# Column sums spread over the second half of a step, and another order of the second norm's end, in a fused graph network on one core

## The edit

VectorE takes the column sums one tile further ahead, `cols(t + 3)`, in two halves behind `head_low` and `gelu_low(t, 5)` in place of `cols(t + 2)` at the step's start. `norm2_end` stands behind `gelu_low(t, 3)` in every step; before it stood behind `gelu_low(t, 4)` in layers 1 and 2 and ahead of `gelu_low(t, 3)` in the last. GpSimd runs `gain2` ahead of `gain1` in every step; before it did so in the last layer alone. TensorE's `spread` and ScalarE's `bend` of tile t+2 stand behind block 1 in place of block 2.

```diff
@@ GpSimd, step
+                if there(t - 1):
+                    gain2(t - 1, layer(t - 1))
+                if there(t + 1):
+                    gain1(t + 1, layer(t + 1), 1 - own)
                 if ends:
-                    if there(t - 1):
-                        gain2(t - 1, layer(t - 1))
-                    if there(t + 1):
-                        gain1(t + 1, layer(t + 1), 1 - own)
                     root3(t - 2)
-                else:
-                    if there(t + 1):
-                        gain1(t + 1, layer(t + 1), 1 - own)
-                    if there(t - 1):
-                        gain2(t - 1, layer(t - 1))
@@ ScalarE, step
+                    if m == 1:
+                        bend(t + 2)
                     if m == 2:
-                        bend(t + 2)
                         norm1(t + 1)
@@ TensorE, step
-                    if m == 2:
+                    if m == 1:
                         spread(t + 2)
@@ VectorE, cols
-            def cols(s):
+            def cols(s, graphs=range(G)):
...
-                    for g in range(G):
+                    for g in graphs:
...
+                    if G - 1 not in graphs:
+                        return
@@ VectorE, step
+                if isinstance(t, int) and t == -1:
+                    cols(1)
...
-                cols(t + 2)
                 recip(t + 1)
...
-                if ends:
-                    norm2_end(t - 1)
                 gelu_low(t, 3)
-                if fronts:
-                    first_cols(t, 0)
+                norm2_end(t - 1)
                 gelu_low(t, 4)
-                if fronts:
-                    first_cols(t, 1)
                 if ends:
                     moments3(t - 2)
+                head_low(t + 1, 1 - own)
+                next_cols(t, (0, 1), fronts)
+                gelu_low(t, 5)
+                next_cols(t, (2, 3), fronts)
+                gelu_low(t, 6)
+
+            def next_cols(t, graphs, fronts):
+                if fronts and t < STEPS - 1:
+                    outer_cols(t - STEPS + 3, graphs)
                 else:
-                    norm2_end(t - 1)
-                head_low(t + 1, 1 - own)
-                gelu_low(t, 5)
-                if fronts:
-                    first_cols(t, 2)
-                gelu_low(t, 6)
-                if fronts:
-                    first_cols(t, 3)
-
-            def first_cols(t, g):
-                if t == STEPS - 3:
-                    outer_cols(0, [g])
-                if t == STEPS - 1:
-                    outer_cols(1, [g])
+                    cols(t + 3, graphs)
```

More of the change, by code:

```diff
@@ L1295, in _ @@
             eng.wait_ge(cols_in, 32)
-            def cols(s):
+            def cols(s, graphs=range(G)):
                 if there(s):
                     l, slot = layer(s), slot_of(s)
-                    eng.wait_ge(x_ready, s + 1)
-                    wait(eng, bent, s)
-                    for g in range(G):
+                    if 0 in graphs:
+                        eng.wait_ge(x_ready, s + 1)
+                        wait(eng, bent, s)
+                    for g in graphs:
                         for a in range(2):
```

## The computation

```python
for l in range(attn_w.shape[0]):
    si = x @ attn_w[l, :d]
    sj = x @ attn_w[l, d:]
    scores = si[:, :, None] + sj[:, None, :] + attn_b[l]
    scores = jnp.where(scores >= 0, scores, 0.2 * scores)
    scores = jnp.where(mask, scores, -jnp.inf)
    attn = jax.nn.softmax(scores, axis=-1)
    agg = jnp.einsum('bij,bjd->bid', attn, x)
    h = layernorm(x + agg, g1[l], beta1[l])
    ff = jax.nn.gelu(h @ W1[l] + b1[l], approximate=False) @ W2[l] + b2[l]
    x = layernorm(h + ff, g2[l], beta2[l])
```

## Baseline

| | before |
|---|---|
| median of 3 runs | 1830.48 us (1827.89 to 1835.59) |
| profiled execution | 1827.79 us, span 1825.9 us |
| TensorE (PE) matmuls busy | 1644.1 us (90%) |
| VectorE (DVE) busy | 1525.0 us (84%) |
| ScalarE (ACT) busy | 1276.7 us (70%) |
| GpSimd (POOL) busy | 926.3 us (51%) |
| GpSimd: each of the four scalings, 48 times | 2354 to 2433 ns |
| `norm2_end`'s line L1428 (with later norms), 192 times | 886 ns |
| a column sum, L1306, 384 times | 491 ns |

### Profiler output for the unedited kernel

The page is one execution under the profiler, slowest core; times in us unless marked ns, Lnnn a source line. Parts: engine busy times, 40 slices in busy tenths (PEclk is TensorE's granted clock), DMA queues, the critical chain, the costliest instruction groups (busy, mean ns, idle before and its releaser), DMA issues.

```text
span 1825.9 us, 35130 instructions
## 1 busy us (share of the span) xinstructions
PE 1644.1 (90%) x10748; PEld 1190.4 (65%) x10748; DVE 1525.0 (84%) x4605; ACT 1276.7 (70%) x2753; POOL 926.3 (51%) x650
## 2 busy tenths in 40 slices
PE   3698989999999999999999998998948999999985
PEld 3466666767767776776776665665636777767763
DVE  4488998899888889888889898888868888888872
ACT  2588877877777777777777786776726667677664
POOL 1346655654455554445565664675534445445432
PEclk9799999999999999999999999999979999999997
DMA  8301000010000000000000000000000011010001
GB/s 286 98 24 36 17 23 11 6 35 0 0 0 0 0 0 0 0 0 0 27 29 25 13 24 24 13 24 26 27 6 1 18 36 33 21 36 18 30 24 35
DMA packets 49871, 46.85 MB, mean 26 GB/s; under 512 B 2432, under 2 KB 48176, under 8 KB 49776
## 3 DMA queue, kind: packets, MB, share of 16 engines
q1 hardware_dynamic: 48656, 42.92, 7.6%
q0 software_dynamic: 400, 1.97, 0.3%
q10 hardware_dynamic: 720, 0.81, 0.1%
HBM read 37.29 MB, written 8.39 MB: 25 GB/s over the span
## 4 chain that ended last, share of the span: by engine, by line
PE 53%; DVE 17%; ACT 15%; issue 9%; POOL 4%; DVEq 1%; DMA 1%; ACTq 0%; POOLq 0%
PE bank L981 18%; PE bank L994 16%; DVE junk L1306 4%; PE bank L1088 3%; PE bank L1054 3%; ACT bank L729 3%; ACT gt L727 2%; DVE z L1350 2%; PE bank L1044 2%; DVE gt L1375 2%; PE bank L969 2%; POOL xin L614 2%; PE bank L1064 2%; PE bank L949 2%; ACT z L712 1%
## 5 line engine op out<-in xcount | busy, mean ns | idle before, releaser
L994 PE MATMUL bank<-w2h,gt 128*128 (+1 forms) x3072 | 568.5, 274 | 2.7 <-DVE b1c L1289 2.7
L981 PE MATMUL bank<-ht,w1h 128*128 128x512 f16 x1536 | 463.2, 384 | 63.3 <-DVE gt L1375 62.5
L727 ACT ACTIVATE gt<-bank,b1c 128x512 f16<-128x512 f32 x384 | 262.8, 684 | 263.9 <-PE bank L981 262.9
L994 PE MATMUL bank<-w2l,gt 128*128 (+1 forms) x1536 | 420.2, 274 | 0.0
L1375 DVE TENSOR_TENSOR gt<-bank,gt 128x512 f16<-128x512 f32 x384 | 259.3, 685 | 99.7 <-ACT bank L729 99.5
L994 PEld LDWEIGHTS bank<-w2h,gt 128*128 128x128 f16 x3072 | 301.8, 98 | 58.4 <-DVE b1c L1289 3.1
L479 POOL TENSOR_TENSOR rstd<-ve,half 128x4 f32<-128x4 f32 x96 | 98.0, 1020 | 461.6 <-DVE ve L1340 378.7
L981 PE MATMUL bank<-ht,w1l 128*128 128x512 f16 x768 | 294.1, 383 | 0.0
L981 PEld LDWEIGHTS bank<-ht,w1h 128*128 (+1 forms) x1536 | 147.1, 98 | 177.0 <-issue 39.8
L729 ACT ACTIVATE bank<-bank,b1c 128x512 f32<-128x512 f32 x384 | 251.6, 655 | 0.0
L994 PEld LDWEIGHTS bank<-w2l,gt 128*128 128x128 f16 x1536 | 150.9, 98 | 43.5 <-issue 0.3
(11 more groups left out here) (203 smaller groups left out, 3390.2 us busy)
## 6 DMA issues: line engine op xcount, KB each, us to landing
xs<-in_x SPq DMA_DIRECT2D x16, 512.0 KB, 4.6
xin<-in_x SPq DMA_DIRECT2D x16, 512.0 KB, 3.7
out<-xin SPq DMA_DIRECT2D x16, 512.0 KB, 3.2
adji<-in_adj SPq DMA_DIRECT2D x28, 256.0 KB, 3.7
xin<-in_L_gnn_W SPq DMA_DIRECT2D x8, 512.0 KB, 3.8
gt<-in_L_gnn_W SPq DMA_DIRECT2D x2, 1024.0 KB, 17.8
z<-in_adj SPq DMA_DIRECT2D x4, 256.0 KB, 8.0
hb<-in_L_gnn_W SPq DMA_DIRECT2D x1, 1024.0 KB, 9.2
```

The costliest lines, as they stand in the source:

```text
L727: eng.activation(gt[:, 0, m, :], hid[HID[m]][:, :], ACT.Gelu, scale=1.0 / WS, bias=b1c[:, l, m:m + 1]).then_inc(gh_done, 1)
L981: ins = eng.matmul(hid[HID[m]][:, :], w[:, l, k, m * 128:(m + 1) * 128], ht[own][:, a, k, :], start=(n == 0), stop=(n == 3 * KD - 1))
L994: ins = eng.matmul(pair(ff, g), gt[:, a, k, g * N:(g + 1) * N], w[:, l, k, :], start=(k == 0 and a == 0 and w is w2h and g % 2 == 0), stop ...
```

## Expected

The prediction took TensorE to bound the main loop (busy 49.65 of 50 us). About 22 main-loop steps at +3.5 us (77), 11 early at +2 (22) and 12 last-layer at +2 (24) gave +120 us: 1950 us, range 1900 to 1990.

## Timing with the edit

Run time went up by 10.9%.

The changed kernel takes 2030.24 us (median of 4 runs, 2026.35 to 2031.39) against 1829.18 us before: a ratio of 1.1088, 95% interval 1.1056 to 1.112, so 201 us or 11% slower. The prediction had the side and the place, but not the size: 1950 us, 1900 to 1990.

What follows compares the result with a forecast made beforehand.

Steps and rivals of the forecast that it cites:

- The collision: Near each step's end: first four column sums fall under GpSimd's four long instructions, 2.20 and 2.56 us instead of 0.42.
- The stall of a step: Main loop: TensorE waits for block 5's low half, on at 736.0 instead of 732.43, a new 3.6 us a step.
- The failed step: Sum over the kernel: main-loop steps +3.5 us (77), early steps +2 (22), last layer +2 (24), together +120 us.
- The early steps and the last layer: 11 early steps, their column sums already held up, at +2 us (22); 12 last-layer steps at +2 (24).
- The other side: Sums slip between GpSimd's instructions, block 5 not late, idle and early stalls go: about 1805 us; faster by over 0.5%: 0.04.

## Looking back

### Why the prediction was right on the collision and short in its size

The prediction was slower by 120 us at 1950 us; measured were 201 us more, 2030 us. The main cause: VectorE's column sums now stand where GpSimd scales x and the heads, and four of them a step last until a scaling ends, up to 2.6 us in place of 0.42. The low half of hidden block 5, in order behind them, comes late, TensorE idles 3.9 us a step for it, and in most steps it then goes on at a lower clock. The collision and the idle time were forecast; the lower clock was not.

**The collision: right, and the main cause.** The prediction had the first four column sums of a step held up by GpSimd's four scalings, as four of them had been once already near the end of the last layer in the kernel before. In the changed kernel they take 1.30, 2.60, 2.58 and 2.57 us where a free one takes 0.42. With the scalings cut to 8 of 256 columns, and nothing else changed, the kernel took 1745.9 us instead of 2030.2: the loss and more is gone. With the sums moved and the norm's end and the scalings' order left as before it took 1990.4 us, with only the norm's end and the scalings' order changed 1889.1 us. The Trainium skill's page "SBUF — State Buffer" (section "SBUF: two separate sides") says that VectorE and GpSimd have one pair of SBUF ports in common, held exclusively for a whole instruction, and that a VectorE instruction in a two-port mode, or with two SBUF inputs against a GpSimd instruction that reads SBUF, needs it. The trace agrees for the sums, with both inputs in SBUF: 2.6 us instead of 0.42. The second norm's end, four instructions with one SBUF tensor as input, took 4.15 us instead of 1.37; no row here shows in which mode they ran. A low half, which reads PSUM and one SBUF tensor, took 0.69 us beside a scaling (at 729.91 us in the kernel before) and 0.69 us without one (at 715.52 us with the scalings cut short).

**The stall of a step: right.** The prediction had TensorE wait 3.6 us more a step for block 5's low half, which makes a main-loop step 28.2 us. In the trace the gap is 3.89 us, and the four of twenty main-loop steps in which TensorE went on at full clock took 28.4 us. Putting block 5's low half ahead of the sums brought 2030 down to 1944 us; that also took two of the four sums out of the scalings.

**What the stall does to TensorE afterwards: missed.** The failed step: the forecast's sum counted the gap alone and let TensorE go on at its old speed, a term put at nothing without a reason. In the other sixteen of the twenty main-loop steps the granted clock is lower in the 4.9 us behind the gap: 0.50 in eight (1.2 GHz throughout) and 0.65 in eight (2.4 GHz at first, then 1.2, then 2.4 again). The first block's six matmuls and the eight that gather the neighbours took 2.44 + 2.44 us in a step with 0.65, and 1.46 + 1.73 us in one with 1.00. The steps with 0.65 take 30.0 to 30.1 us and those with 0.50 some 30.9, so that the mean is 30.06 us, 1.7 us above the undisturbed 28.4. Over the whole kernel TensorE's idle time rose by 128.6 us, near the 120 that were forecast, and its busy time by 74.9 us with the same matmuls; a gathering matmul went from 392 to 532 ns in the mean. That is the term left out, and it is nearly the whole miss of 80 us. It is read from steps of one trace with the same gap and different clocks; with the sums' move alone, too, gaps of 2.7 to 3.0 us gave steps of 27.4 us at full clock and of 28.8 to 29.1 at a lower one. No run changed the clock by itself, and why one gap lowers it and the next does not stays open. The kernel before had such a case: in its last layer TensorE went on at 0.65 after 2.83 us of idling (990.45 to 995.35 us).

**The early steps and the last layer: too low, for the same reason.** Both were put at +2 us a step, the early ones because their sums had been held up before, the last layer's without a reason. They rose by 4.3 (26.39 to 30.67) and 3.7 us (27.50 to 31.17). In the early steps the idle time alone rose by 1.9 us a step, as forecast; the other 2.4 us are busy time, with the granted clock down from 1.00 to 0.90. In the last layer the idle time rose by 2.4 us a step and the busy time by 1.3, with the clock down from 0.96 to 0.92. In the main loop the idle time rose by 3.7 us a step against 3.5 forecast, and the busy time by 1.7.

**The other side, a gain of 25 us, did not come:** it needed the sums to slip between GpSimd's instructions. One does at each boundary, but only one, so four sums need four boundaries, 9.9 us of GpSimd's run (718.06 to 727.95).

### What to carry to other kernels

Before an instruction of VectorE with two SBUF inputs is moved, look in the timeline for GpSimd's long SBUF instructions at its new place: it can last until one of theirs ends, and it delays all that stands behind it in VectorE's order. A gap on a TensorE that was busy throughout can cost more than its length: here gaps of 3.9 us were followed by a lower clock in 16 of 20 steps, and gaps of 1.2 to 1.7 us, with the sums back at the step's start, in none of 20. Look at the granted clock behind gaps of the same size in the trace, and put that into the sum. Move a run of long GpSimd instructions and the VectorE work that collides with it together, so that they do not meet: here the sums' move alone lost 164 us and the run's move alone 63. No run here shows a placing in which the full scalings and the sums do not meet.

### What was not expected of the hardware

- Gaps of the same length end at different clocks: after 3.94 us of idling TensorE went on at 1.00 (700.65 us, six matmuls in 1.46 us), after 3.89 us at 0.57 (729.02 us, the same six in 2.44 us). Shorter gaps lowered it too: after 2.43 us, in the kernel with block 5 ahead, the next 4.4 us had 0.61, while after 2.96 us in an early step of the kernel before (restart at 238.02 us) the next 4.9 us had 1.00.
- When sums and scalings both queue, they alternate: each sum ends as one scaling ends, and the next scaling, where it was ready, is longer (2.54 us at 722.91, against 2.35).
- The kernel before had collisions of this kind as well (a sum of 2.34 us at 148.37 us). With the scalings cut short the changed order takes 1746 us against its 1826; how much of that is collisions was not measured apart.
